# One-hot tiles of an edge step: two ScalarE passes and a broadcast compare, against tensor_scalar compares on VectorE

### Which function is being tuned?

```python
q, k, v = (feat @ Wq), (feat_c @ Wk), (feat_c @ Wv)        # (N, 4, 64) each
e    = einsum('ehd,ehd->eh', k[src], q[dst]) / sqrt(256)
emax = segment_max(e, dst, num_segments=N)
ex   = exp(e - emax[dst])
a    = ex / segment_sum(ex, dst, num_segments=N)[dst]
ft2  = segment_sum(v[src] * a[..., None], dst, num_segments=N)
```

### What does the change do?

ScalarE's two passes for `hot_w` (square of node minus edge's destination, then 1 minus that, cut off at zero) are taken out. VectorE builds `hot_w` with one `tensor_scalar` of 128x512 (add the window's offset, compare with 0.0), two steps ahead, at the end of its step. `hot_e` is built by four `tensor_scalar` compares of 128x128 with two operands of one value for each partition, in place of one broadcast compare of 128x512; the small subtraction that made `local` is gone with its semaphore.

```diff
-                    nc.vector.tensor_scalar(local[:, :], meta[:, u, G:2 * G], c.win_base[:, bass.ds(i, 1)], None, ALU.subtract).then_inc(local_ready, 1)
...
                     wait(v, sums_ready, i - U + 1)
-                    v.wait_ge(local_ready, i + 1)
-                    nc.vector.tensor_tensor(hot_e[:, u, :, :], bcast(c.iota[:, 0:P].unsqueeze(1), 1, G),
-                                            bcast(local[:, :].unsqueeze(2), 2, P), ALU.is_equal).then_inc(hot_e_ready, 1)
+                    for g in range(G):
+                        m = nc.vector.tensor_scalar(hot_e[:, u, g, :], c.iota[:, 0:P], c.win_base[:, bass.ds(i, 1)],
+                                                    meta[:, u, G + g:G + g + 1], ALU.add, ALU.is_equal)
+                    m.then_inc(hot_e_ready, 1)
+                if not one or i + 2 < NS:
+                    build_hot_w(i + 2, (u + 2) % U, turn + (u + 2) // U)
+
+            def build_hot_w(s, u, turn):
+
+                v.wait_ge(rows_in[u], 32 * (turn + 1))
+                nc.vector.tensor_scalar(hot_w[:, u, :], nodes[:, u, :], c.win_nodes[:, bass.ds(s, 1)], 0.0, ALU.add, ALU.is_equal).then_inc(hot_w_ready, 1)
             v.wait_ge(top_set, 1)
+            build_hot_w(0, 0, 0)
+            build_hot_w(1, 1, 0)
             loop(v, LAST, body)
...
-            def distance(s, u, turn):
-
-                act.wait_ge(rows_in[u], 32 * (turn + 1))
-                nc.scalar.activation(hot_w[:, u, :], nodes[:, u, :], ACT.Square, bias=c.win_nodes[:, bass.ds(s, 1)]).then_inc(distance_ready, 1)
-
-            def build_hot_w(s, u):
-
-                act.wait_ge(distance_ready, s + 1)
-                nc.scalar.activation(hot_w[:, u, :], hot_w[:, u, :], ACT.Relu, bias=1.0, scale=-1.0).then_inc(hot_w_ready, 1)
-            for s in range(U):
-                distance(s, s, 0)
-                build_hot_w(s, s)
...
-                    if more and g == G // 2:
-                        distance(s + U, u, turn + 1)
...
-                if more:
-                    build_hot_w(s + U, u)
```

More of the change, by code:

```diff
@@ L457, in edge_phase @@
     absent = take([P, G])
-    local = take([P, G])
     grpmax = take([P, G, H])
@@ L483, in edge_phase @@
         max_link, max_ready, score_ready, shift_ready = sem("max_link"), sem("max_ready"), sem("score_ready"), sem("shift_ready")
-        distance_ready = sem("distance_ready")
-        local_ready = sem("local_ready")
         gather_begins, turn_begins = sem("gather_begins"), sem("turn_begins")
@@ L626, in body @@
                 nc.scalar.activation(decay[:, u, :], fall[:, u, :], ACT.Exp)
-                more = not isinstance(s, int) or s + U < NS
                 act.wait_ge(p_ready, s + 1)
                 for g in range(G):
-                    if more and g == G // 2:
-                        distance(s + U, u, turn + 1)
                     for h in range(H):
```

### What did one profiled run look like?

One profiled execution on the slowest core, in us unless ns is written; L12 is line 12 of the kernel. 1 busy time (PEld: TensorE's weight loads), 2 busy tenths in 40 slices (PEclk: granted clock), 3 DMA queues, 4 the chain that ended last, 5 costly groups with the idle time before them and its releaser, 6 DMA issues. The chain is left out here.

```text
span 3431.7 us, 82092 instructions
## 1 busy us (share of the span) xinstructions
PE 3148.6 (92%) x18201; PEld 2594.0 (76%) x18202; DVE 2875.6 (84%) x8905; ACT 2692.6 (78%) x9968; POOL 2064.4 (60%) x2159
## 2 busy tenths in 40 slices
PE   4989999999999999999999999999999987999910
PEld 2658888888888888888888888888888867999800
DVE  5349999988989898998989898899989877999923
ACT  1349998989989998988999999899999975777700
POOL 0046666666666666666666666666666643444466
PEclk7989999999999999999999999999999988999955
DMA  6357767776767766776667676777667752111134
GB/s 189 140 159 205 200 204 202 202 203 201 205 199 205 201 205 199 201 203 201 204 203 204 201 205 201 203 202 203 203 202 206 202 160 43 48 46 46 44 65 93
DMA packets 358981, 592.80 MB, mean 173 GB/s; under 512 B 130136, under 2 KB 238294, under 8 KB 358774
## 3 DMA queue, kind: packets, MB, share of 16 engines
q0 software_dynamic: 144400, 467.07, 45.7%
q1 hardware_dynamic: 208234, 119.00, 13.9%
q10 hardware_dynamic: 6316, 6.40, 0.6%
HBM read 556.37 MB, written 35.89 MB: 173 GB/s over the span
## 5 line engine op out<-in xcount | busy, mean ns | idle before, releaser
L527 POOL DMA_INDIRECT arena<-kv_tab,arena x1756 | 1747.5, 995 | 858.2 <-issue 551.3
L633 ACT ACTIVATE arena<-arena 128x64 f32<-128x64 f32 x7024 | 1767.9, 335 | 0.0
L657 PE MATMUL psum<-arena 128*128 128x260 f32 x3512 | 1050.1, 408 | 0.0
L647 PE MATMUL psum<-arena 128*128 x3512 | 875.8, 392 | 10.8 <-ACT arena L616 10.8
L647 PEld LDWEIGHTS psum<-arena 128*128 128x128 f32 x3512 | 634.7, 191 | 86.2 <-issue 12.4
L548 DVE TENSOR_TENSOR arena<-arena,psum 128x1024 f32<-128x1024 f32 x439 | 536.1, 1221 | 142.5 <-DMA arena<-kv_tab,arena 136.4
L657 PEld LDWEIGHTS psum<-arena 128*128 128x128 f32 x3512 | 566.0, 191 | 63.7 <-issue 0.6
L588 DVE TENSOR_REDUCE arena<-arena 128x16 f32<-128x1024 f32 x439 | 532.5, 1213 | 0.0
L677 PEld LDWEIGHTS psum<-arena 128*128 128x128 f32 x3512 | 435.4, 192 | 115.4 <-DVE arena L584 95.0
L557 DVE SCALAR_TENSOR_TENSOR arena<-arena,psum 128x65 f32 x1756 | 484.7, 277 | 4.8 <-PE psum L657 4.6
L669 PEld LDWEIGHTS psum<-arena 128*128 128x128 f32 x3512 | 459.2, 191 | 30.1 <-DVE arena L543 1.4
(11 more groups left out here) (137 smaller groups left out, 2906.6 us busy)
## 6 DMA issues: line engine op xcount, KB each, us to landing
arena<-dst_pad SPq DMA_DIRECT2D x439, 128.0 KB
arena<-kv_tab,arena POOLq DMA_INDIRECT x1756
kv_tab<-arena SPq DMA_DIRECT2D x49, 256.0 KB, 2.0
arena<-meta_tab SPq DMA_DIRECT2D x439, 6.0 KB
arena<-flag_tab SPq DMA_DIRECT2D x439, 8.0 KB
xt_tab<-arena SPq DMA_DIRECT2D x49, 130.0 KB, 1.8
h_tab<-arena SPq DMA_DIRECT2D x49, 128.0 KB, 1.8
arena<-h_tab SPq DMA_DIRECT2D x49, 128.0 KB, 3.6
```

The costliest lines, as they stand in the source:

```text
L527: pool.indirect_dma_start(out=kv[:, u, g, :], out_offset=None, in_=T.kv_tab[:, :], in_offset=bass.IndirectOffsetOnAxis(ap=meta[:, u, g:g + ...
L633: m = nc.scalar.activation(pv[:, u, g, h, 0:D], kv[:, u, g, F + h * D:F + (h + 1) * D], ACT.Copy, scale=pv[:, u, g, h, D:W])
L647: m = nc.tensor.matmul(qe[u % 2][:, g, :], hot_w[:, u, g * P:(g + 1) * P], qw, start=True, stop=True)
L657: m = nc.tensor.matmul(sums[su % 2], hot_e[:, su, g, :], pv[:, su, g, :, :].rearrange("p h w -> p (h w)"), start=(g == 0), stop=(g == G - 1))
```

### How long did it take before?

| what | value |
|---|---|
| time, median of 3 runs | 3439.61 us (3434.62 to 3441.18) |
| span of the profiled execution | 3431.7 us |
| TensorE matmul busy | 3148.6 us (92%) |
| VectorE busy | 2875.6 us (84%) |
| ScalarE busy | 2692.6 us (78%) |
| GpSimd busy | 2064.4 us (60%) |

### What happened to the run time?

Run time went up by 6.9%.

The changed kernel takes 3677.55 us (median of 4 runs, 3672.2 to 3683.78) against 3440.39 us for the kernel before on the same chip: ratio 1.069, 95% interval 1.0672 to 1.0708. That is 237 us, or 0.54 us for each of the 439 edge steps.

A forecast was written before the change was run, and what follows sets the result against it. The VectorE-TensorE loop was taken to bound the 439 edge steps: 0.52 us added between scan and next step, less 0.27 us of gather wait, net 0.25 us a step or 110 us, so 3550 us, range 3495 to 3650.

The forecast's parts named there:

- Slower, by a loop through VectorE and TensorE: Edge steps: VectorE and TensorE hold each other; next step begins 0.52 us later; slower by over 0.2%, chance 0.88.
- The wide compare from int16 at some 490 ns, 0.41 us held: VectorE's new 512-element tensor_scalar between scan and next step: some 490 ns long, holding the engine 0.41 us.
- The four compares at 286 ns each, 0.82 us held: VectorE's four new compares after the scan: each like one that took 286 ns, together holding the engine 0.82 us.
- The gather wait, 0.27 us a step, given back in full: VectorE's wait for gathered rows, 46.5 us in 1000 us, comes back whole: 0.27 us a step.
- Its ground, that the gathers begin earlier because ScalarE is free: Gathers wait for ScalarE's last pass on a buffer, so without its two passes they start earlier; the step is also longer.
- The small subtraction gives nothing: Removing VectorE's subtraction gains nothing, as it stood ahead of a 0.19 us wait for the score transpose.
- 0.25 us predicted: Net lengthening of each edge step; times 439 steps it is 110 us.
- The slow case that the prediction named: VectorE's wide compare reads int16 at one element a cycle, adding another 0.25 us a step: 3660 us; no chance given.

### Why was the prediction wrong on the size?

The main cause, shown by the runs: VectorE and TensorE work in one loop, and the one-hots stand in the stretch between the scan and the next step's first VectorE instruction, for which TensorE waits. The change lengthens that stretch from 1.05 to 1.77 us a step (means of 1000 to 2000 us), 0.72 us. In the part of the step behind it, from that first instruction to TensorE's transpose of the scores, 0.18 us come back (4.54 to 4.36 us), some 0.14 us of them as gather waits that end. From the transpose to the next scan it takes 0.31 us in both. 0.54 us times 439 steps is the 237 us measured. With the wide compare alone moved out of the stretch, into the idle time ahead of the scan, the kernel took 3507.2 us in place of 3677.6 us.

- **Slower, by a loop through VectorE and TensorE: right.** The prediction took the loop from the dependences and let the next step begin later by what is added between scan and next step. In seven kernels that stretch took from 1.05 to 1.77 us, while the rest of the step stayed within 0.18 us, and never grew.
- **The wide compare from int16 at some 490 ns, 0.41 us held: right.** It took 489 ns (median 469) and held 0.39 us. The Trainium skill, "VectorE: DVE Perf Modes", section "The perf-mode tier table", has `tensor_scalar` of fp32 in SBUF at twice the rate of `tensor_tensor`. The trace agrees by the element: `tensor_scalar` took 286 ns for 128 and 448 ns for 439 elements, 0.52 ns for each further one, and `tensor_tensor` 0.65 us for 512 and 1.22 us for 1024 (with one input in PSUM), 1.1 ns for each. In whole instructions of 512 elements it is 469 against 654 ns.
- **The four compares at 286 ns each, 0.82 us held: this is the first step that failed.** The compare it was taken from had one operand with a value for each partition; the new ones have two. They took 328 ns (median) and held 1.01 us together. With the second operand taken out (and the addition that used it) they took 269 ns and the kernel 3561.9 us, 116 us less than the changed one, and inside the predicted range of 3495 to 3650 us.
- **The gather wait, 0.27 us a step, given back in full: this is the second step that failed.** The wait does go (46.5 to 0.3 us in 1000 us), but VectorE sat in it while TensorE was busy with matmuls that come ahead of the transpose of the scores, and only what outlasted them made TensorE late. Before the change, a step with a gather wait of 0.20 us was 5.77 us between the starts of its scans, and one with 0.37 us 5.91 us; the 70 of 170 steps with a wait below 0.22 us, 33 of them with less than 0.06 us, took 5.77 us in the mean, and the 100 others 5.99 us. So a wait of 0.20 us cost nothing. From VectorE's first instruction to the transpose it was 4.40 us in those 70 steps and 4.54 us in all, so that the waits cost some 0.14 us a step, not 0.27 us. What came back in all is the 0.18 us above; its other 0.04 us the prediction did not have, and no run isolates them.
- **Its ground, that the gathers begin earlier because ScalarE is free: mostly wrong.** With ScalarE's two passes cut short and all else as before, the gather wait stayed at 39.0 us and the kernel gained 21 us. With ScalarE's passes kept and only the four compares in place, it fell to 6.2 us in steps of 6.08 us. It is for the most part the longer step that hides the gathers.
- **The small subtraction gives nothing: right.** Put back in the kernel with one operand, it filled a wait; without it VectorE idles 0.40 us ahead of the scan in place of 0.19 us.

The two misses add up: 0.70 - 0.52 = 0.18 us from the stretch as one step of the timeline shows it (1.74 us, against 1.04 us before), and 0.27 - 0.18 = 0.09 us from what came back. With 0.25 us predicted that makes 0.52 us, close to the 0.54 us measured. The slow case that the prediction named, int16 input at one element a cycle, came near the measured time (it gave 3660 us), by luck: the wide compare took 469 ns.

The two halves of the change don't add up by themselves. With only the wide one-hot on VectorE the kernel lost 49 us, with only the four compares 74 us, with both 237 us. The stretch from scan to next step grows by 0.27, 0.32 and 0.72 us. Before, the one broadcast compare held VectorE for 0.90 us after the scan's start (it started 0.33 us behind it and took 0.65 us, of which 0.08 us overlap the next instruction), but the next step's first instruction started only 1.04 us after it, right behind TensorE's transpose of the scan's result (that ran from 2006.52 to 2006.75 us, and the instruction started at 2006.78 us). Some 0.14 us more of work fit in there for free, and each half uses them, as do both together. And the gather waits, worth some 0.14 us a step or 61 us, can be given back only once, and each half has already used most of them.

### What carries over to other kernels?

Where two engines hand work to and fro in one loop, ask of each instruction not only how long it is but whether the other engine waits behind it: the same compare, which holds VectorE 0.39 us, cost 170 us more behind the scan than ahead of it. Cost a replacement by a row with the same number of operands of each kind, not only the same shape. And count an idle time as recoverable only as far as the step falls when it is absent: here short gather waits lay under the other engine's work.

### What did the runs show of the hardware?

- A second operand with one value for each partition and the addition that uses it make a 128x128 `tensor_scalar` 59 ns longer: 328 against 269 ns (medians). Single rows of the kernel before speak for the operand as the cause: a second operation with a constant added nothing to 128x1 (148 against 153 ns), while one value for each partition in place of a constant made 439 elements a row 52 ns longer (441 against 389 ns).
- Replacing one broadcast compare of 512 elements (654 ns) by four `tensor_scalar` compares of 128 was a loss, though these are faster by the element (0.52 against 1.1 ns, above). At 0.52 ns, 128 elements are 67 of the 286 ns that such a compare took; by that estimate the other 219 ns are a fixed part, and it is paid four times, if partly overlapped. With two operands the four held VectorE 1.01 us, and the kernel took 188 us more than with one broadcast compare; with one operand it took 72 us more.
- These compares vary, from 307 to 565 ns, where the broadcast compare stays within 652 to 655 ns. From 1000 to 2000 us of the changed kernel, 605 of the 620 compares overlap a gather issue of GpSimd, and 55 of these took over 370 ns; none of the other 15 took over 331 ns. In the kernel with the wide compare moved it is 75 of 632 against none of 28, and with the wide one-hot back on ScalarE 140 of 630 against none of 28. In one such step of the changed kernel the four compares span 1.34 us in place of 1.08 us, yet the instruction behind them starts 1.04 us after the first of them, in place of 1.01 us: most of the extra length holds nothing up.

```profile
2009.44 1.34 DVE L596 TENSOR_SCALAR arena<-arena 128x128 f32<-128x128 f32 x4
2009.75 0.99 POOL L524 DMA_INDIRECT arena<-kv_tab,arena  x1 [0.30 <-issue]
2010.48 0.57 DVE L605 TENSOR_SCALAR arena<-arena 128x512 f32<-128x512 int16 x1
```

  The Trainium skill, "SBUF — State Buffer", section "SBUF: two separate sides", says that VectorE in its faster two-port mode and GpSimd share one pair of ports, and that the second to come is blocked until the first has ended. That long compares come only beside a gather issue agrees with that; but most compares beside one were not long, and no run here took GpSimd away, so the cause stays open.
